# One-hot compares with the value as a repeated second input, in a graph network with packed edges

### What does this kernel compute?

```python
def layer0(h, w_s, w_n, src, dst):
    messages = (h @ w_n)[src]
    agg = segment_sum(messages, dst, num_segments=12500)
    return relu(h @ w_s + agg)

def layer1(x, src, dst, ...):
    xs, xd = x[src], x[dst]
    att = sigmoid(xs @ W_att[:d] + xd @ W_att[d:] + b_att)
    messages = (xs @ W_msg + b_msg) * att
    aggregated = segment_sum(messages, dst, num_segments=12500)
    ...  # GRU of aggregated and x, then batch norm over the nodes

h = relu(layernorm(x)); x = x + layer0(h, ...)
h = relu(layernorm(x)); x = x + layer1(h, ...)
```

### What does the change do?

The compare against one value per partition becomes a compare of two tensors: the second is the same value, repeated along the row by a step of zero. Output, first input, widths and number of operations stay as they are; `offsets` and `hot` are bf16, `move_c` is f32.

```diff
                     k = reach[0] + frame - j + 2
                     w = len(reach) * P
-                    last = v.tensor_scalar(hot[:, s - PACKS[g][0], 0:w], offsets[:, k * P:k * P + w],
-                                           move_c[:, s:s + 1], None, ALU.is_equal)
+                    last = v.tensor_tensor(hot[:, s - PACKS[g][0], 0:w], offsets[:, k * P:k * P + w],
+                                           move_c[:, s:s + 1].to_broadcast([P, w]), ALU.is_equal)
                 last.then_inc(hot_ready, 1)
```

### Where does the old version spend its time?

One profiled execution on the slowest core, in us unless ns is written; L12 is line 12 of the kernel. 1 busy time (PEld: TensorE's weight loads), 2 busy tenths in 40 slices (PEclk: granted clock), 3 DMA queues, 4 the chain that ended last, 5 costly groups with the idle time before them and its releaser, 6 DMA issues.

```text
span 4219.0 us, 62880 instructions
## 1 busy us (share of the span) xinstructions
PE 2452.2 (58%) x17528; PEld 2127.1 (50%) x17528; DVE 2558.4 (61%) x10227; ACT 1040.6 (25%) x3065; POOL 3173.3 (75%) x3166
## 2 busy tenths in 40 slices
PE   3445446666666666666655555555565566666665
PEld 2344345555555555555545545544554555555554
DVE  5555545555555555555546666666666666666665
ACT  3555100000000000000013333333333333333333
POOL 6777777777777777777767777777777777777774
PEclk8555555555555555555556666666656655555556
DMA  5222222222222222222222222222222222222223
GB/s 132 77 79 74 57 57 59 59 59 59 59 59 59 60 58 59 59 59 59 59 55 65 64 64 64 64 64 65 64 64 64 64 64 64 65 64 64 64 64 99
DMA packets 212909, 275.57 MB, mean 65 GB/s; under 512 B 60677, under 2 KB 162094, under 8 KB 212577
## 3 DMA queue, kind: packets, MB, share of 16 engines
q0 software_dynamic: 100960, 219.78, 21.1%
q1 hardware_dynamic: 111908, 55.32, 4.6%
HBM read 241.97 MB, written 32.89 MB: 65 GB/s over the span
## 4 chain that ended last, share of the span: by engine, by line
POOL 62%; issue 22%; DMA 4%; PE 4%; DVE 4%; ACT 1%; SPq 1%; POOLq 0%; DVEq 0%; ACTq 0%
POOL rows L528 62%; PE ps L1428 4%; DMA rows<-msg_table,idxC 3%; DVE select L1331 1%; ACT gate L770 1%; SPq L426 1%; DVE dstC L1219 1%; DMA out<-rows 0%; ACT rows L629 0%; DMA rows<-in_x,idx 0%; DVE packed_s L1210 0%; DVE idxC L1222 0%; DVE packed_w L1214 0%; DVE moveT L1084 0%; DVE agg L956 0%
## 5 line engine op out<-in xcount | busy, mean ns | idle before, releaser
L1428 PE MATMUL ps<-select,rows 128*128 128x128 f32 x6318 | 1642.9, 420 | 1415.3 <-DVE select L1331 693.8
L1428 PEld LDWEIGHTS ps<-select,rows 128*128 128x128 f32 x6318 | 1329.9, 301 | 1609.0 <-DVE select L1331 731.1
L528 POOL DMA_INDIRECT rows<-msg_table,idxC x1564 | 1525.8, 976 | 494.3 <-issue 477.5
L528 POOL DMA_INDIRECT rows<-h_table,idxC x1149 | 1174.0, 1022 | 350.1 <-issue 349.8
L1202 DVE TENSOR_SCALAR h0s<-offsets,move_c 128x384 bf16<-128x384 bf16 (+2 forms) x3228 | 800.2, 318 | 246.8 <-PE ps L1525 131.8
L770 ACT ACTIVATE gate<-adx,rows 128x128 f32 (+1 forms) x1568 | 543.4, 393 | 1364.0 <-DMA rows<-msg_table,idxC 1364.0
L1331 DVE SCALAR_TENSOR_TENSOR select<-win,dstC,gate 128x128 f32<-128x128 f32 x1568 | 448.2, 347 | 581.8 <-ACT gate L770 574.1
L528 POOL DMA_INDIRECT rows<-in_x,idx x306 | 321.3, 1050 | 110.1 <-issue 91.1
L1525 PEld LDWEIGHTS ps<-values,h0s 128*128 128x128 bf16 x8499 | 314.4, 105 | 126.9 <-DVE h0s L1202 96.4
L1525 PE MATMUL ps<-values,h0s 128*128 128x4 bf16 x8499 | 310.3, 167 | 78.3 <-DVE h0s L1202 76.6
L956 DVE TENSOR_TENSOR agg<-agg,ps 128x248 f32 (+3 forms) x196 | 81.0, 413 | 436.9 <-PE ps L1428 434.0
(11 more groups left out here) (194 smaller groups left out, 2614.1 us busy)
## 6 DMA issues: line engine op xcount, KB each, us to landing
rows<-msg_table,idxC POOLq DMA_INDIRECT x1564, 2.5
rows<-h_table,idxC POOLq DMA_INDIRECT x1149, 2.5
msg_table<-msgb SPq DMA_DIRECT2D x98, 72.0 KB, 1.6
x_rows<-x1b SPq DMA_DIRECT2D x98, 64.0 KB
h1t_blocks<-h1T SPq DMA_DIRECT2D x98, 64.0 KB
h_table<-h0s SPq DMA_DIRECT2D x14, 448.0 KB, 3.0
h1T<-h1t_blocks SPq DMA_DIRECT2D x98, 64.0 KB, 2.0
adx<-x_rows SPq DMA_DIRECT2D x98, 64.0 KB
```

Of the source, the lines that this page charges most:

```text
L528: pool.indirect_dma_start(out=rows[:, par, j, 0:width], out_offset=None, in_=table, in_offset=bass.IndirectOffsetOnAxis(ap=of[:, par, j:j ...
L1428: return t.matmul(ps_agg[:, par, at:at + P], lhsT=rows[:, par, j, 0:D], rhs=select[:, par, j], start=(j == 0), stop=(j == end - 1), skip_g ...
```

### What were the times without the change?

| what | value |
|---|---|
| time, median of 3 runs | 4232.95 us (4231.87 to 4233.71) |
| span of the profiled execution | 4219.0 us |
| GpSimd (POOL) busy | 3173.3 us (75%) |
| VectorE (DVE) busy | 2558.4 us (61%) |
| TensorE (PE) matmuls busy | 2452.2 us (58%) |
| ScalarE (ACT) busy | 1040.6 us (25%) |
| the compares of the diff (line L1202), 3228 of them | 800.2 us busy |
| start to start of undisturbed gathers | 1.25 us |
| one step of layer 1, near 2820 us | 20.51 us |

### What happened to the run time?

The edit cost 10.4% of the run time.

The changed kernel took 4675.52 us, median of 4 runs (4668.11 to 4682.52), beside 4233.33 us for the kernel before: a ratio of 1.1042, 95% interval 1.1025 to 1.1059, or 442 us slower. The range of the prediction ended at 4465.

What follows compares the result with a forecast made beforehand. The prediction took GpSimd's row gathers to bound the kernel and VectorE's slowness to be absorbed; 1.0 us net of gather waiting times 169 packings, 170 us, or two thirds of it, led to 4390 us, range 4300 to 4465.

Steps and rivals of the forecast that it cites:

- That GpSimd's gathers bound the kernel, with VectorE's own slowness absorbed: Gathers run almost back to back; VectorE, idle over 6 us per step, absorbs some 3.6 us more work per 20.5 us step.
- The durations: VectorE's changed compares: about 555 ns at 384 elements (328 before) and 420 at 256, 615 us more VectorE time in all.
- The waiting of the gathers, 1.0 us net per packing: Gathers beside compares: 1.4 us of waiting per step, less at most 0.4 us already there; times 169 packings, 170 us.
- The sum: Half the sum of squared compare intervals, 1.8 us squared, times 16 gathers per 20.5 us: 1.4 us of waiting per step.
- The price of a wait for one compare, 1.4 us per packing: A gather, 0.12 us after starting, waits for the one running two-input compare to end: 1.4 us per step.
- The phases "as kind as today's": If gathers and VectorE's operations meet as favourably as before the change, the loss is two thirds of 170 us.
- The other side: Short compares slip between gathers as before and take no more from them, leaving 4233 us; the forecast gave "same" 5%.

### Why was the prediction right in kind and far too small?

**The main cause.** The kernel got 442 us slower (4233.33 to 4675.52 us) because a compare of two tensors that both lie in SBUF keeps GpSimd's gathers waiting, and the gathers are what bounds the kernel. All of the loss is in their duration: 369 us in layer 1 (976 to 1211 ns each) and 93 us in the packed steps of layer 0, 462 us beside 461.6 us of added span. With the offsets of layer 1 read from PSUM, so that one tensor of the two comes from SBUF, the same compares took the same time (547 against 550 ns at 384 elements) and the kernel 4300.89 us. The profile had pointed there: beside a 2.28 us select with two SBUF inputs a gather took 2.06 us instead of 0.94. The Trainium skill, SBUF — State Buffer, section "SBUF: two separate sides", says that VectorE with two SBUF inputs and a GpSimd operation that reads SBUF exclude each other and that the one which comes second is blocked; the trace agrees, the gather ended 0.82 us after the select. The page has this last for the whole of one instruction; the runs show it over six or seven instructions in a row, and there the runs decide.

**That GpSimd's gathers bound the kernel, with VectorE's own slowness absorbed: right.** VectorE's compares gained 1396.3 - 800.2 = 596 us of busy time. Compares that were slower still (607 ns at 384 elements) but had one tensor input, from PSUM, in layer 1 gave 4305.58 us: more VectorE time, no loss from it.

**The durations: right.** 555 ns was expected at 384 elements and 420 at 256; they are 550 and 417. About 615 us of busy time was expected, 596 came.

**The waiting of the gathers, 1.0 us net per packing: wrong, and this is the step that failed.** The sum took it that a gather waits only for the one two-input operation that is running, as it had done beside four selects in a row. In layer 1 gathers lost 369 us over 96 packings, 3.8 us each. There a gather that came up in a group of compares right behind four selects waited to the end of the whole group, six or seven compares, in 182 of 194 groups. Between 2400 and 4600 us 173 such gathers lost 1.78 us on average, 149 of them over 1 us, while 182 gathers in groups behind another operation lost 0.05 us. What made the difference, but for the 12 groups, was whether VectorE had had a moment's pause since the selects. With one added wait for the selects to end, which moves the compares from 0.08 us before that end to 0.03 us after it, the kernel took 4349.91 us (1.0292 of the kernel before, where the change alone has 1.1042) and 368 gathers behind the selects lost 0.12 us on average. That difference of 0.075 is some 317 us, the greater part of the 442.

**The price of a wait for one compare, 1.4 us per packing: about twice too high.** Where gathers do get in between compares, they lost 0.72 us per packing in the compares of layer 1 (with the added wait) and 0.81 us in those of layer 0, against 0.28 and 0.13 us before the change. Net of that it is some 90 us for all packings, where the sum had 170. That the kernel with the added wait comes near the forecast of 4390 us is luck in part: longer waits beside layer 0's select, which the sum did not have, made up for about half of what it had too much.

**The phases "as kind as today's", which would have left two thirds of the sum: not so beside layer 0's select.** The gathers that the 2.28 us select held started 0.20 us (median) after its start, where they had started 1.04 us after it before the change. Between 800 and 2200 us such a gather lost 1.75 us (63 gathers, all over 1 us), against 0.88 us before the change (77 gathers, 45 of them over 1 us, between 800 and 2100 us). In all of layer 0 that is 44 of the 93 us. So these 93 us, 1.3 us for each of 73 packings, come near the forecast of 1.0 us by the sum of two terms and not by its mechanism alone.

**The other side, that short compares slip between gathers and the time stays at 4233 us:** it did not come true for compares with two SBUF tensors. For compares with one SBUF tensor at most it did: with the offsets from PSUM the gathers of layer 1 took 964 ns, 12 ns less than before the change.

**What stays open:** why a gather can get in between two compares once there has been a pause, though the compares of a group follow each other without one; why a pause one instruction earlier is enough; why the wait ends with the group even where the next selects follow without a pause (93 of the 182 gathers that lost over 1 us); and why 12 groups behind the selects let gathers in. A small one-input operation in between (4649.53 us) and a small operation with a PSUM input in between (4648.97 us) did not help, so the kind of instruction ahead does not explain it. That it is GpSimd's reading of the indices which is blocked is not shown by any run here; what is shown is that the wait ends with VectorE's operation and that 0.82 us of the gather follow.

### What carries over to other kernels?

Where GpSimd issues the gathers that bound a kernel, price each VectorE operation by how many of its tensors come from SBUF before pricing its duration: in layer 1 compares of 547 ns with one SBUF tensor cost nothing here, equally slow ones (550 ns) with two SBUF tensors 375 us. Keep the repeated value a scalar operand, or put one tensor in PSUM. Where two SBUF inputs can't be avoided, look in the timeline for gathers that last to the end of a run of several VectorE operations; one wait, ahead of the run, for VectorE's own operations before it to end took back some 317 us here.

### What did the runs show of the hardware that was not expected?

- A run of two-input VectorE operations can hold a gather for several operations, not one: a gather of 0.94 us lasted up to 3.95 us, to the end of seven compares that ran on from four selects without a pause.
- A pause of 0.03 us between the selects and the compares, in place of an overlap of 0.08 us, is enough for gathers to get in between the later compares too, and it costs VectorE next to nothing: the same seven compares take 2.97 us (median) with it and 2.96 without. Groups of six take 2.76 us behind one operation and 2.50 behind another, whether gathers get in or not, because the first have five compares of 384 elements and the second four.
- With its f32 offsets in PSUM, the compare in scalar form takes 607 ns at 384 elements, the two-tensor form 547 ns.
